# One transformer pass on eight cores: all engines' programs laid out anew, inputs in pieces on two queues, 32-row score products

## The chip, the cores and the metric

The kernel runs on one Trainium2 chip, on all 8 cores at once, with one launch. Each core computes 2 of the 16 sequences of the batch (128 tokens by 128 features each); nothing is exchanged between cores. The metric is the device time in microseconds of the slowest core. Engines are named as in the profile: PE (TensorE), DVE (VectorE), ACT (ScalarE), POOL (GpSimd), SP (SyncE, which here only issues DMAs).

## What is computed

The reference, cut to its mathematics. Every core does all of it for its own two sequences.

```python
x = rotate_pairs(x, theta, phi)                        # 4-element groups, per-sequence angles
# adapter: per-sequence expert, 128 -> 32 -> 32 -> 128, residual, LayerNorm with gamma, beta
h = gelu(x @ down_W.T + down_b)
h = where(valid, h @ expert_W[id].T + expert_b[id], h) + domain_emb[id]
x = layernorm(h @ up_W.T + up_b + x) * gamma + beta
# attention block, 16 heads of 8, with a bias per head and a key mask
scale, shift = split(silu(sin_emb(t)) @ W_ada + b_ada)
x = ln(x) * (1 + scale) + shift
p = softmax(mask(q @ k.T / sqrt(8) + attention_bias))  # 128 x 128 per head
x = x + (p @ v) @ Wo + bo
h = ln(x) * g2 + beta2
x = x + (u * sigmoid(1.702 * u)) @ W2 + b2             # u = h @ W1 + b1, 128 -> 512
# style-conditioned mixture, 8 experts 128 -> 512 -> 128, two used per token
h = instance_norm(ln(x) * ln_g + ln_b) * gamma_style + beta_style
gates = top2(softmax(h @ router_w)), renormalised
return x + sum_e gates[e] * (relu(h @ w1[e] + b1[e]) @ w2[e] + b2[e])
```

## The kernel before

Every engine's program is written out by hand, one call per step, and engines meet only through counting semaphores: an engine that waits holds up all that stands behind the wait on it. So the order of the calls at the end of each engine's block is the schedule. Step names carry the sequence (b = 0, 1), the attention step (s = 0 to 7, four heads each, four steps to a sequence) or the expert unit (n = 0 to 15, eight experts to a sequence).

**Inputs.** SP issues all loads: indices (L266), `vec_sb` with small vectors (L267), three stretches of the matrices (`mat_sb`, L268, L271, L279), `sml_sb` (L269, L280), x (L270), the mask, the attention bias of sequence 0 in 1 MB (L273), expert weights 0 to 3 (L275, 512 KB each), the bias of sequence 1, expert weights 4 to 7 (L278). About 8.5 MB in all.

**Front.** DVE reduces the rotation and time-step angles to a range of pi, ACT takes the sine; DVE picks the adapter's expert matrix, PE combines it with the up projection; two LayerNorms per sequence follow (`stats` L1040, `moments` L1044, `deviation` L1049 on DVE, then a power of -0.5 on POOL, L299). Between them PE and ACT walk through the small style network (`style_*`), five products of two columns each, with fillers (L588: products of zeros) between them. `keys` (L1086, DVE) writes the keys of a sequence as four copies, each with one head of a group of four kept. `queries` (L425, ACT) writes the queries in four pieces of 32 rows into `q_g`, zero elsewhere, so that a score product (L699) contracts over 128 rows with 96 zero ones.

**Attention.** For each step: PE adds the mask (L695) and the score product into one PSUM bank; DVE adds the bias, takes the negated row maximum (`maxima`, L1103); ACT takes the exponential (`exps`, L438); PE transposes; ACT (`turned_high`, L444) and DVE (`turned_low`, L1111) split the result into a high and a low bf16 part; PE multiplies with the values (L726 to L728), normalises through DVE, projects. Residual sums are made on DVE (L1092, L1131, L1151) and POOL (L335).

**Expert weights** are split into bf16 high and low parts while attention runs: w1 high on ACT (`weights_high`, L417), w1 low on POOL (L316), w2 high on DVE (L1215), w2 low on POOL for experts 0 and 2 (L322) and on DVE for the six others (L1221).

**Experts.** Unit n: `expert_up` (12 products of 128 columns, L802 to L804) into one of three banks, `hidden` (bias and relu; even units on ACT, L490, odd ones on DVE, L1230), `hidden_high` (ACT, L499), `hidden_low` (even units POOL, L330, odd ones DVE, L1240), `expert_down` (12 products, L819 to L821), `gated_sum` (DVE, L1250). Four buffers (`SLOTS`) hold hidden activations. The feed-forward layer, normalisations and router of sequence 1 are woven in between the units of sequence 0 (`turn_gates`, `route`, L1196 to L1211).

Of the kernel before, what the change touches and what calls it, by code (L numbers as in the profile page):

```python
# [13 lines left out]
ALU = mybir.AluOpType  # L14
# [10 lines left out]
T = NB * S  # L25
# [27 lines left out]
def table(*columns):  # L53
# [10 lines left out]
    ("angle", 2 * NB), ("offset", 3 * NB), ("freq", 1), ("sign", 1), ("iota_p", 1), ("e16", 4), ("down_b", 1),  # L64
    ("b_scale", 1), ("b_shift", 1), ("bq", 1), ("bk", 1), ("g2", 1), ("beta2", 1), ("ln_g", 1), ("ln_b", 1),
    ("hyp_b1", 1), ("hyp_b2", 1), ("sty_b1", 1), ("sty_g", 1), ("sty_b", 1), ("head4", HG),
    ("before", E * E), ("exp_b1", E * FC))

MAT, NMAT = table(
    ("adapt_w", 128), ("rep_a", A), ("ident", 128), ("down_w", A), ("hyp_w2", SH), ("sty_w1", SH // 2),  # L70
    ("W_ada", 2 * D), ("gamma_rows", D), ("beta_rows", D),
    ("Wq", D), ("Wk", D), ("Wv", D), ("Wo", D), ("bv_rows", S), ("bo_rows", D),
    ("W1", FF), ("W2", FF), ("b2_rows", D), ("router_w", E))
MID, LATE = MAT["W_ada"][0], MAT["W1"][0]

SML, NSML = table(
    ("up_w", D), ("expert_b", A), ("domain_emb", A), ("ident32", A), ("subj", SE), ("hyp_w1", SH),
    ("sty_w2", 2 * D), ("exp_b2", D), ("b1_rows", 128), ("chunk", FF))
SML_LATE = SML["exp_b2"][0]


def build(nc, xT, bias, mask, idx, vecs, mats, smls, experts, out):
    with ExitStack() as ctx:
# [9 lines left out]
        sml_sb = sb("sml_sb", [64, NSML])  # L93
        idx_sb = sb("idx_sb", [128, 3 * NB], I32)
        mask_sb = sb("mask_sb", [128, T], U8)
        x_sb = sb("x_sb", [128, 2, T])
# [7 lines left out]
        def sml(n, rows, j=0, w=None):  # L104
            return sml_sb[0:rows, SML[n][0] + j:SML[n][0] + j + (SML[n][1] if w is None else w)]
# [4 lines left out]
        warm = sb("warm", [128, 4])  # L110
        idle = sb("idle", [128, 512], BF16)

        idf = sb("idf", [128, 3 * NB])
        ang = sb("ang", [128, 3 * NB])
        turns = sb("turns", [128, 3 * NB])
        red = [sb(f"red{n}", [128, 3 * NB]) for n in range(8)]
        trig = sb("trig", [128, 3 * NB])
        signed_sin = sb("signed_sin", [128, NB])
# [60 lines left out]


        UP_BANKS = 3

        Q, K, VR = (P[3], P[7]), (P[4], P[5]), (P[6], P[6])
        CHAIN = (P[5], P[6])

# [3 lines left out]
        def score_bank(s):  # L189
            return P[s % UP_BANKS]  # L190
# [1313 lines left out]
```

## Time and profile before

| | us |
|---|---|
| median of the three timed runs | 89.6 (89.02 to 90.98) |
| the profiled execution | 87.38 |
| its span on the slowest core (core 5) | 85.4 (other cores 83.7 to 85.2) |
| PE busy | 72.0 |
| DVE busy | 66.8 |
| ACT busy | 55.6 |
| POOL busy | 31.4 |

Durations below come from the profiled execution. Its time is 1.98 us above its span (what lies ahead of the first and behind the last instruction) and 2.2 us below the median of the timed runs. "Busy" counts an instruction from start to end; on PE, and a little on the others, neighbours overlap, so the distance between starts is shorter than a duration. A span's start is 0; a time such as 22.47 is a moment on that scale.

### The profile page before, as it was taken

What the parts mean: (1) busy time and instruction counts of PE and PEld (TensorE: products, weight loads), DVE (VectorE), ACT (ScalarE), POOL (GpSimd) and SP (SyncE); (2) the same over time, 40 slices, a digit from 0 to 9 for tenths busy, and PEclk for the clock granted to TensorE, in tenths of its full rate; (3) what the DMA queues carried; (4) which work ended last, traced back from release to release, by engine and by line L of the source; (5) the groups of instructions that cost most, each with busy time, mean ns of one, the idle gap of its engine ahead of it and who ended that gap; (6) DMA issues with size and microseconds to landing.
All of it is one profiled execution on the core that took longest, in us unless ns stands there. A gap on an engine that the chain in (4) does not pass through costs nothing.

```text
span 85.4 us, 2053 instructions; the slowest of 8 cores (83.7 to 85.4 us)
## 1 busy us (share of the span) xinstructions
PE 72.0 (84%) x701; PEld 49.6 (58%) x701; DVE 66.8 (78%) x248; ACT 55.6 (65%) x142; POOL 31.4 (37%) x44
## 2 busy tenths in 40 slices
PE   4984999856994579997999999895999899959980
PEld 1324474433462174563856635495899789949860
DVE  4259439676999597489987994699989999999960
ACT  6004871639749999778923894489799379858600
POOL 7010042419995100900292244205707605513500
PEclk9999999999999995799858999999999999999999
DMA  0989999999999970000000000000000000100001
GB/s 1 95 217 305 308 294 313 303 319 357 276 347 347 316 204 12 0 0 4 8 0 0 0 0 0 0 8 0 0 0 0 8 0 0 37 1 0 0 0 35
DMA packets 2905, 8.78 MB, mean 103 GB/s; under 512 B 592, under 2 KB 976, under 8 KB 2640
## 3 DMA queue, kind: packets, MB, share of 16 engines
q1 hardware_dynamic: 2896, 8.67, 34.3%
q8 instruction: 5, 0.08, 0.4%
q14 instruction: 4, 0.03, 0.1%
HBM read 8.54 MB, written 0.13 MB: 102 GB/s over the span
## 4 chain that ended last, share of the span: by engine, by line
PE 47%; DMA 15%; DVE 15%; ACT 9%; SPq 6%; issue 5%; POOL 1%; DVEq 0%
DMA w_sb<-in_experts 15%; PE bank L699 9%; PE bank L819 5%; ACT probs L438 4%; PE bank L588 4%; PE bank L821 4%; PE bank L820 4%; PE bank L802 3%; PE bank L804 3%; PE bank L803 3%; PE bank L754 3%; PE bank L695 2%; ACT q_g L425 2%; PE bank L712 2%; DVE ff L1144 2%
## 5 line engine op out<-in xcount | busy, mean ns | idle before, releaser
L588 PE MATMUL bank<-idle 128*128 128x512 bf16 x47 | 15.8, 449 | 1.2 <-DVE idle L959 1.2
L330 POOL TENSOR_TENSOR hide_low<-hide,hide_high 128x512 bf16<-128x512 f32 x8 | 9.3, 1169 | 12.5 <-ACT hide_high L499 9.1
L819 PE MATMUL bank<-w_high,hide_high 128*128 128x128 bf16 x64 | 11.5, 219 | 1.2 <-issue 1.0
L299 POOL TENSOR_TENSOR rstd<-var,neghalf 128x1 f32<-128x1 f32 x10 | 5.8, 583 | 18.0 <-DVE var L1049 18.0
L438 ACT ACTIVATE probs<-negs,negmax 128x128 f32<-128x128 f32 x32 | 10.4, 393 | 2.5 <-DVE negmax L1103 2.5
L499 ACT ACTIVATE hide_high<-hide 128x512 bf16<-128x512 f32 x16 | 9.7, 627 | 3.3 <-DVE hide L1230 2.7
L699 PE MATMUL bank<-k_bd,q_g 128*128 128x512 f32 x16 | 9.6, 686 | 2.5 <-ACT q_g L425 1.7
L802 PE MATMUL bank<-hT_high,w_high 128*128 128x128 bf16 x64 | 11.4, 220 | 0.2 <-DVE hT_low L1183 0.2
L316 POOL TENSOR_TENSOR w_low<-w_sb,w_high 128x512 bf16<-128x512 f32 x8 | 9.3, 1185 | 6.0 <-ACT w_high L417 6.0
L821 PE MATMUL bank<-w_high,hide_low 128*128 128x128 bf16 x64 | 11.5, 219 | 0.0
L820 PE MATMUL bank<-w_low,hide_high 128*128 128x128 bf16 x64 | 11.5, 219 | 0.0
L804 PE MATMUL bank<-hT_high,w_low 128*128 128x128 bf16 x64 | 11.3, 219 | 0.0
L803 PE MATMUL bank<-hT_low,w_high 128*128 128x128 bf16 x64 | 11.3, 219 | 0.0
L490 ACT ACTIVATE hide<-bank,vec_sb 128x128 f32<-128x128 f32 x32 | 9.1, 369 | 0.5 <-PE bank L804 0.5
L1103 DVE CUSTOM_DVE_ANT_0 negs<-bank,bias_sb 128x128 f32<-128x128 f32 x32 | 7.3, 283 | 1.4 <-issue 1.4
L588 PEld LDWEIGHTS bank<-idle 128*128 128x128 bf16 x47 | 4.6, 114 | 5.4 <-issue 3.2
L819 PEld LDWEIGHTS bank<-w_high,hide_high 128*128 128x128 bf16 x64 | 6.2, 97 | 1.9 <-issue 1.6
L417 ACT ACTIVATE w_high<-w_sb 128x512 bf16<-128x512 f32 x8 | 4.9, 628 | 3.2 <-DMA w_sb<-in_experts 3.2
L802 PEld LDWEIGHTS bank<-hT_high,w_high 128*128 128x128 bf16 x64 | 6.3, 98 | 0.6 <-DVE hT_low L1183 0.5
L712 PE MATMUL bank<-mat_sb,probs 128*128 128x128 f32 x32 | 4.6, 278 | 2.0 <-DVE pT_low L1111 1.3
L1240 DVE SCALAR_TENSOR_TENSOR hide_low<-hide,hide_high 128x512 bf16<-128x512 f32 x8 | 6.3, 793 | 0.0
L1250 DVE SCALAR_TENSOR_TENSOR acc<-bank,gates,acc 128x128 f32<-128x128 f32 x16 | 5.5, 346 | 1.0 <-PE bank L821 0.7
(198 smaller groups left out, 181.2 us busy)
## 6 DMA issues: line engine op xcount, KB each, us to landing
w_sb<-in_experts SPq DMA_DIRECT2D x8, 512.0 KB, 15.6
bias_sb<-in_bias SPq DMA_DIRECT2D x2, 1024.0 KB, 13.0
mat_sb<-in_mats SPq DMA_DIRECT2D x1, 640.0 KB, 7.2
mat_sb<-in_mats SPq DMA_DIRECT2D x1, 580.0 KB, 21.9
mat_sb<-in_mats SPq DMA_DIRECT2D x1, 256.0 KB, 4.4
x_sb<-in_xT SPq DMA_DIRECT2D x1, 256.0 KB, 5.4
sml_sb<-in_smls SPq DMA_DIRECT2D x1, 192.0 KB, 20.9
sml_sb<-in_smls SPq DMA_DIRECT2D x1, 168.0 KB, 4.8
```

Source lines behind the costliest of these rows:

```text
L316: pool.tensor_tensor(w1_low[:, e, :], w_sb[:, e, 0:FF], w1_high[:, e, :], ALU.subtract).then_inc(s_w_low, 1)
L330: pool.tensor_tensor(hide_low[:, slot, :], hide[:, slot, :], hide_high[:, slot, :], ALU.subtract).then_inc(s_low_pool, 1)
L438: ins = act.activation(probs[:, b, h, :], negs[:, g, j, :], ACT.Exp, scale=-1.0, bias=negmax[:, b, h:h + 1])
L499: act.activation(hide_high[:, slot, :], hide[:, slot, :], ACT.Copy if on_act(n) else ACT.Relu).then_inc(s_high, 1)
L588: pe.matmul(bank[:, :], idle[:, 0:128], idle[:, :], start=True, stop=True)
L699: pe.matmul(score_bank(s)[:, :], q_g[:, b, g, :], k_bd[:, b, :, :].rearrange("p j k -> p (j k)"), start=False, stop=True).then_inc(s_score, 1)
L802: pe.matmul(bank[:, col], w1_high[:, e, col], hT_high[:, b, :], start=True, stop=False)
L803: pe.matmul(bank[:, col], w1_high[:, e, col], hT_low[:, b, :], start=False, stop=False)
L804: ins = pe.matmul(bank[:, col], w1_low[:, e, col], hT_high[:, b, :], start=False, stop=True)
L819: pe.matmul(down_bank(n), hide_high[:, slot, tok], w2_high[:, e, col], start=(c == 0), stop=False)
L820: pe.matmul(down_bank(n), hide_high[:, slot, tok], w2_low[:, e, col], start=False, stop=False)
L821: ins = pe.matmul(down_bank(n), hide_low[:, slot, tok], w2_high[:, e, col], start=False, stop=(c == FC - 1))
```

## The change

Nearly every line of the programs moves. What changes in substance:

1. Inputs: all constant tables lie in one flat tensor and are loaded as twelve contiguous pieces (`PIECES`), indices inside `vec`. ACT issues two of them (`early`, `sml`), SP the rest; x comes per sequence, each bias in two halves, only two experts ahead of the bias of sequence 1. The bias rows of `bv`, `bo`, `b2` are no longer loaded as 128-row tables.
2. Front: the expert choice moves from DVE to POOL; the two angle reductions are interleaved; addition of epsilon (`var`) moves from DVE to POOL (L394); silu from a table; table loads are placed by hand.
3. Queries in one piece (`q_sb`); a score product contracts over the 32 rows of its group. Bias with DVE in all steps: `ADDED` is empty, so `maxima` stands as it was.
4. Residual sums: x, the output bias, attention output and feed-forward output accumulate in one PSUM bank (`SUMS`), the DVE and POOL additions go; PE recomputes three products for it (`residual_again`), ACT copies the sum out once per sequence (`output_in`).
5. w2 low for all eight experts on POOL; six hidden buffers in place of four; units 0 to 7 use two banks, later ones three.
6. The order of all steps on PE, ACT, DVE and POOL.

The core of the diff (`...` marks what is left out):

```diff
         @block.sync
...
-            sp.dma_start(idx_sb[:, :], idx).then_inc(s_idx, 16)
-            sp.dma_start(vec_sb[:, :], vecs).then_inc(s_vec, 16)
...
+            load(sp, "vec")
+            for b in range(NB):
+                sp.dma_start(x_sb[:, b, :, :], xT[b]).then_inc(s_x[b], 16)
+            load(sp, "norm")
+            load(sp, "ada")
+            load(sp, "qkv")
...
         @block.scalar
+            load(act, "early")
+            load(act, "sml")
...
-                for g in range(GROUPS):
-                    rows = slice(g * GR, (g + 1) * GR)
-                    act.activation(q_g[rows, b, g, :], Q[b][rows, 0:S], ACT.Identity, scale=QSCALE, bias=bq_scaled[rows, :]
+                act.activation(q_sb[:, b, :], query_bank(b), ACT.Identity, scale=QSCALE, bias=bq_scaled[:, :]).then_inc(s_qT, 1)
...
-                pe.matmul(score_bank(s)[:, :], q_g[:, b, g, :], k_bd[:, b, :, :].rearrange("p j k -> p (j k)"),
+                rows = slice(g * GR, (g + 1) * GR)
+                pe.matmul(score_bank(s)[:, :], q_sb[rows, b, :], k_bd[rows, b, :, :].rearrange("p j k -> p (j k)"), start=False, stop=True
...
+            def residual_again(b):
+                pe.wait_ge(s_n3, b + 1)
+                pe.wait_ge(p_rows, 1)
+                pe.matmul(SUMS, x2T[:, b, :], ident, start=True, stop=False)
+                pe.matmul(SUMS, ones_row[:, :], both_rows[:, :], start=False, stop=False)
+                pe.matmul(SUMS, ctxT[:, b, :], mat("Wo"), start=False, stop=False)
...
             def inverse_root(n, b):
-                pool.wait_ge(s_var[n], b + 1)
+                pool.wait_ge(s_mv[n], b + 1)
+                pool.tensor_scalar(var[:, n, b:b + 1], mv[:, n, b, 1:2], IN_EPS if n == 4 else LN_EPS, None, ALU.add).then_inc(s_var[n], 1)
...
             def weights2_low(e):
-                if low_on_dve(e):
-                    return
                 pool.wait_ge(s_w2_high, e + 1)
...
-        SLOTS = 4
+        SLOTS = 6
...
+        UP_BANK = (0, 1, 0, 1, 0, 1, 0, 1, 2, 0, 1, 2, 0, 1, 2, 0)
```

How it moves instructions, at three places. First ACT, between the style network (`sty`, `style_b`, `soft`) and the first exponentials (`probs`). Before:

```order
L397 ACTIVATE sty<-bank 64x2
L417 ACTIVATE w_high<-w_sb 128x512
L403 ACTIVATE style_b<-bank,vec_sb 128x2
L404 ACTIVATE soft<-bank,vec_sb 128x2
L405 ACTIVATE soft<-bank,vec_sb 128x2
L407 ACTIVATE soft<-soft 128x2
L417 ACTIVATE w_high<-w_sb 128x512 x2
L425 ACTIVATE q_g<-bank,bq_scaled 32x128 x4
L430 ACTIVATE v_high<-bank 128x16x8
L417 ACTIVATE w_high<-w_sb 128x512
L438 ACTIVATE probs<-negs,negmax 128x128 x12
```

The same stretch of ACT in the changed kernel:

```order
L517 ACTIVATE sty<-bank,vec_sb 64x2
L523 ACTIVATE style_b<-bank,vec_sb 128x2
L524 ACTIVATE soft<-bank,vec_sb 128x2
L525 ACTIVATE soft<-bank,vec_sb 128x2
L530 ACTIVATE soft<-soft 128x2
L532 ACTIVATE soft<-soft 128x2
L541 ACTIVATE q_sb<-bank,bq_scaled 128x128
L501 ACT_TABLE_LOAD
L536 ACTIVATE w_high<-w_sb 128x512
L556 ACTIVATE probs<-negs,negmax 128x128 x8
L562 ACTIVATE pT_high<-bank 128x512 x2
```

Three of four weight casts (`w_high`) move from ahead of the first exponentials to behind step 3; the queries are one instruction; a table load stands between them and the exponentials, with the style logarithm (L532) now ahead of it.

Second POOL, from the gamma of the style network on (`w_low` is the low part of w1 at L421 and of w2 at L425; `var` and `rstd` are one inverse root). Before, from the first weight on:

```order
L316 TENSOR_TENSOR w_low<-w_sb,w_high 128x512 x4
L322 TENSOR_TENSOR w_low<-w_sb,w_high 128x512 x2
L316 TENSOR_TENSOR w_low<-w_sb,w_high 128x512 x2
L299 TENSOR_TENSOR rstd<-var,neghalf 128x1
L335 TENSOR_TENSOR z2b<-z,mat_sb 128x128
L316 TENSOR_TENSOR w_low<-w_sb,w_high 128x512 x2
```

and, later in the program of the changed kernel, the end of the weight splitting:

```order
L421 TENSOR_TENSOR w_low<-w_sb,w_high 128x512 x2
L394 TENSOR_SCALAR var<-mv 128x1
L396 TENSOR_TENSOR rstd<-var,neghalf 128x1
L421 TENSOR_TENSOR w_low<-w_sb,w_high 128x512
L394 TENSOR_SCALAR var<-mv 128x1
L396 TENSOR_TENSOR rstd<-var,neghalf 128x1
L421 TENSOR_TENSOR w_low<-w_sb,w_high 128x512
L425 TENSOR_TENSOR w_low<-w_sb,w_high 128x512
L433 TENSOR_TENSOR hide_low<-hide,hide_high 128x512
L425 TENSOR_TENSOR w_low<-w_sb,w_high 128x512
```

Weight splitting on POOL grows from 10 to 16 instructions of 512 columns; the last four stand behind the inverse root of the last norm of sequence 0 (the first `rstd` of these rows), among the first `hide_low`.

Third PE, where the style network stands against the first turned sequence (`nrm`) and the projections (`x2T`). Before:

```order
L635 MATMUL bank<-sty,mat_sb 64x2
L588 MATMUL bank<-idle 128x512 x2
L650 MATMUL bank<-emb,mat_sb 128x2 x2
L588 MATMUL bank<-idle 128x512 x2
L641 MATMUL bank<-sty,sml_sb 128x2 x2
L588 MATMUL bank<-idle 128x512 x2
L661 MATMUL bank<-mat_sb,nrm 128x128
```

Changed:

```order
L752 MATMUL bank<-wcomb,hid 128x128
L757 MATMUL bank<-onehot_s,sty_sb 64x2
L718 MATMUL bank<-idle 128x512 x2
L761 MATMUL bank<-sty,sty_sb 128x2
L718 MATMUL bank<-idle 128x512 x2
L766 MATMUL bank<-sty,mat_sb 128x2
L718 MATMUL bank<-idle 128x512 x2
L770 MATMUL bank<-sty,mat_sb 64x2
L718 MATMUL bank<-idle 128x512 x2
L790 MATMUL bank<-mat_sb,nrm 128x128
```

All of the style network now stands between the second adapter product (L752) and the first turned sequence (L790); before, its first two products came ahead of the adapter.

## Rows read from the trace of the kernel before

**Rows 1.** The page, part 1: busy time of each engine
```profile
PE 72.0 (84%) x701; PEld 49.6 (58%) x701; DVE 66.8 (78%) x248; ACT 55.6 (65%) x142; POOL 31.4 (37%) x44
```

**Rows 2.** Stretches: from:to, length, busy PE, PEld, DVE, ACT, POOL, clock, DMA
```profile
0.00:22.50 22.50, 17.94 (x91) 9.14 (x92) 13.81 (x71) 11.08 (x27) 7.90 (x18) 1.00 0.90 253
22.50:45.70 23.20, 19.85 (x166) 11.79 (x164) 19.32 (x88) 18.01 (x51) 10.02 (x10) 0.85 0.38 125
45.70:55.20 9.50, 8.73 (x46) 4.97 (x45) 7.59 (x26) 6.33 (x12) 3.01 (x7) 1.00 0.00 0
55.20:83.40 28.20, 25.47 (x401) 23.66 (x401) 26.10 (x66) 20.14 (x55) 10.44 (x10) 1.00 0.01 4
```

**Rows 3.** Timeline, first users of loads: start, length, engine, instruction [idle before, releaser]
```profile
2.35 0.17 DVE L967 CAST idf<-idx_sb 128x6 f32<-128x6 int32 x1
5.03 0.17 DVE L971 COPY ang<-vec_sb 128x4 f32<-128x4 f32 x1 [2.23 <-DMA vec_sb<-in_vecs]
6.03 0.29 POOL L294 CAST ident_bf<-mat_sb 128x128 bf16<-128x128 f32 x1 [3.97 <-DMA mat_sb<-in_mats]
15.37 0.63 ACT L417 ACTIVATE w_high<-w_sb 128x512 bf16<-128x512 f32 x1 [1.52 <-DMA w_sb<-in_experts]
```

**Rows 4.** Timeline, the moments between which the stages are measured
```profile
12.30 0.30 DVE L1040 BATCH_NORM_STATS2 st<-bank 128x6 f32<-128x128 f32 x1 [1.20 <-PE bank L627]
19.00 0.63 ACT L417 ACTIVATE w_high<-w_sb 128x512 bf16<-128x512 f32 x1 [1.39 <-DMA w_sb<-in_experts]
19.54 1.50 ACT L425 ACTIVATE q_g<-bank,bq_scaled 32x128 f32<-32x128 f32 x4
22.47 0.40 ACT L438 ACTIVATE probs<-negs,negmax 128x128 f32<-128x128 f32 x1 [0.47 <-DVE negmax L1103]
45.67 0.46 ACT L453 ACTIVATE h2T<-bank,vec_sb 128x128 f32<-128x128 f32 x1 [2.48 <-PE bank L741]
55.20 0.23 PE L802 MATMUL bank<-hT_high,w_high 128*128 128x128 bf16 x1 [0.16 <-DVE hT_low L1183]
83.03 0.35 DVE L1250 SCALAR_TENSOR_TENSOR acc<-bank,gates,acc 128x128 f32<-128x128 f32 x1 [0.20 <-PE bank L821]
```

**Rows 5.** Timeline of PE, two neighbouring products of the style network
```profile
12.20 0.27 PE L631 MATMUL bank<-sty,mat_sb 128*128 128x2 f32 x1
13.28 0.22 PE L635 MATMUL bank<-sty,mat_sb 128*64 128x2 f32 x1
```

**Rows 6.** Groups by line: busy us, mean ns | idle before, releaser
```profile
L438 ACT ACTIVATE probs<-negs,negmax 128x128 f32<-128x128 f32 x32 | 10.4, 393 | 2.5 <-DVE negmax L1103 2.5
L499 ACT ACTIVATE hide_high<-hide 128x512 bf16<-128x512 f32 x16 | 9.7, 627 | 3.3 <-DVE hide L1230 2.7 <-PE bank L821 0.4
L490 ACT ACTIVATE hide<-bank,vec_sb 128x128 f32<-128x128 f32 x32 | 9.1, 369 | 0.5 <-PE bank L804 0.5
L444 ACT ACTIVATE pT_high<-bank 128x512 bf16<-128x512 f32 x8 | 4.4, 591 | 0.3 <-PE bank L712 0.2
L299 POOL TENSOR_TENSOR rstd<-var,neghalf 128x1 f32<-128x1 f32 x10 | 5.8, 583 | 18.0 <-DVE var L1049 18.0
L425 ACT ACTIVATE q_g<-bank,bq_scaled 32x128 f32<-32x128 f32 x8 | 2.9, 358 | 0.2
L1221 DVE TENSOR_TENSOR w_low<-w_sb,w_high 128x512 bf16<-128x512 f32 x6 | 4.0, 680 | 0.0
L316 POOL TENSOR_TENSOR w_low<-w_sb,w_high 128x512 bf16<-128x512 f32 x8 | 9.3, 1185 | 6.0 <-ACT w_high L417 6.0
L380 ACT ACT_TABLE_LOAD x1 | 1.3, 1283 | 0.0
```

**Rows 7.** Timeline: one DVE instruction with POOL idle, and while POOL works
```profile
54.26 0.34 DVE L1177 TENSOR_SCALAR hT<-h3c,rstd,style_b 128x128 f32<-128x128 f32 x1 [0.45 <-POOL rstd L299]
65.11 2.40 POOL L330 TENSOR_TENSOR hide_low<-hide,hide_high 128x512 bf16<-128x512 f32 x2
65.25 1.19 DVE L1177 TENSOR_SCALAR hT<-h3c,rstd,style_b 128x128 f32<-128x128 f32 x1
```

More of the change, by code:

```diff
@@ new lines, in spans, with build @@
+def spans():
+    tables = {"VEC": (VEC, NVEC), "MAT": (MAT, NMAT), "SML": (SML, NSML), "STY": (STY, NSTY), "ROW": (ROW, NROW), "FFB": (FFB, NFFB)}
+    found, at = {}, 0
+    for name, of, first, last, rows in PIECES:
+        places, width = tables[of]
+        lo = 0 if first is None else places[first][0]
+        hi = width if last is None else places[last][0]
+        found[name] = (at, of, lo, hi, rows)
+        at += rows * (hi - lo)
+    return found, at
+SPAN, NFLAT = spans()
+def build(nc, xT, bias, mask, flat, experts, out):
@@ L759, in ff_up @@
+            def ff_up(piece):
+                b, lo, hi, bank = FF_PIECES[piece]
+                pe.wait_ge(s_piece["late"], 16)
                 pe.wait_ge(s_h2, b + 1)
-                for c in range(first, last):
-                    ins = pe.matmul(bank[:, c * S:(c + 1) * S], mat("W1", c * 128, 128), h2T[:, b, :], start=False, stop=(c == last - 1))
+                for c in range(lo, hi):
+                    ins = pe.matmul(bank[:, c * S:(c + 1) * S], mat("W1", c * 128, 128), h2T[:, b, :], start=False, stop=(c == hi - 1))
@@ L809, in expert_down @@
                 e, slot = n % E, n % SLOTS
-                pe.wait_ge(s_w2_low_dve if low_on_dve(e) else s_w2_low_pool,
-                           sum(1 for other in range(e + 1) if low_on_dve(other) == low_on_dve(e)))
+                pe.wait_ge(s_w2_low, e + 1)
                 wait_low(pe, n)
@@ L852, in _ @@
+            context(3)
+            project_v(1)
             scores(5)
+            turn_context(0)
             scores(6)
-            context(2)
+            residual(0)
+            filler(spare(1), 2)
+            attention_out(0)
+            ff_bias(0)
+            masks(7)
+            transposes(4)
             scores(7)
-            context(3)
-            transposes(4)
             transposes(5)
-            ff_bias(0)
-            turn_context(0)
+            turn_ff(0)
+            residual_again(0)
@@ L1362, in _ @@
+            route(1, 0)
+            attended_normed(1)
+            route(2, 0)
+            route(3, 0)
+            gate_weights(0)
+            gate_sum(0)
+            gate_shares(0)
+            gate_out(0)
+            hidden(1)
+            ff_gated(2)
+            ff_gated(3)
+            hidden(3)
+            hidden_low(1)
+            stats(3, 1)
+            output_base(0)
             moments(3, 1)
-            deviation(3, 1)
-            hidden(3)
+            hidden_low(3)
+            hidden(5)
@@ L1399, in _ @@
-            hidden(15)
             gated_sum(11)
-            bias_added(1)
+            hidden_low(15)
             gated_sum(12)
-            hidden_low(15)
             gated_sum(13)
```

1211 lines of the change are left out of this document (645 added, 566 removed).

## The prediction, made before the changed kernel ran

> **What bounds the kernel now.** I read the busy times first, then busy time by stretch, then the timeline at the borders of the stages, then the groups by line. No engine is full: PE is busy for 72.0, DVE for 66.8, ACT for 55.6, POOL for 31.4 of 85.4 us [rows 1]. So the bound has to be read stage by stage. I cut at four moments of the timeline [rows 4]: the first statistics at 12.30 (front), the first exponential at 22.47, the feed-forward input of sequence 0 (`h2T`) at 45.67, the first expert product at 55.20, the last gated sum at 83.03 (ending at 83.38). From there to the end of the span it is 2.0 us (the output's DMA).
>
> In the front no engine is full; it runs at the pace of arriving inputs and of short instructions that wait for one another. Right before the first exponential ACT stands still for 1.39 us because a weight cast waits for expert 2's DMA, and the four query pieces (1.50 us) queue behind it [rows 4]. In the attention stage (23.2 us) ACT is busy for 18.0, DVE for 19.3, PE for 19.9 at a granted clock of 0.85 [rows 2]: three engines near their limits that take turns waiting; the last wait is the 2.48 us in which ACT stands idle before `h2T` [rows 4]. The stretch from 45.7 to 55.2 is the serial chain of sequence 0. In the expert stage (28.2 us) DVE is busy for 26.1 and PE for 25.5 [rows 2]; DVE is the tighter one.
>
> **The change, stage by stage.** I replay the new order with durations of before, and write the expected moment beside the old.
>
> *Front, to the first statistics (12.30).* `vec` shrinks from 65.5 to 21.5 KB and goes first. The nearest rows are the 3 KB index load, used at 2.35, and `vec`, used at 5.03 [rows 3]; I take 3.4. The matrices of the adapter then need some 310 KB in flight, where 324 KB had arrived at 6.03 [rows 3]; I take 5.4. From there POOL needs `picked` (256 columns, half of the 1.19 us of 512 [rows 6], 0.6 us) and seven small steps before `chosen_weights_out` can run. Such small steps aren't in a row; from below I take the 0.17 us of a DVE one [rows 3], from above the 0.58 us of the inverse root [rows 6], and nearer to the first, 0.3 us: 2.1 us. That is 8.1; two products, two copies and the projection of x behind them add about 2.2, as before. First statistics at 10.3, 2.0 earlier. With the two bounds it would be 9.4 or 12.3 (nothing gained).
>
> *To the first exponential (22.47).* The normalisation chain itself would be ready for PE at about 14.2, but PE now walks through the style network first. One step of it with its two fillers takes 13.28 - 12.20 = 1.08 us [rows 5]. The second adapter product ends at 11.2, and four steps follow, the first two with narrower products, so I take 1.0 each: `turn_normed(0)` at about 15.1. Then products, fillers, key and query projection, `keys` (0.7 us) to 17.05. ACT meanwhile does the style tail, the queries in one piece (0.36 where it was 1.50 [rows 4, 6]), a table load of 1.28 [rows 6], one weight cast 0.63, and starts the exponentials at 18.95; scores and maxima are ready at 18.4. So 3.5 us earlier. What went: the DMA wait (1.39), three query pieces (1.1) and the 2.0 of the front; what comes back: the table load, which before stood off the path.
>
> *Attention, to `h2T(0)` (45.67).* Now ACT has in this stretch 28 exponentials at 0.325 us each (10.4 for 32), 6 `turned_high` at 0.55 (4.4 for 8) [rows 6], 3 weight casts at 0.61, and queries, values and context at 0.3: 9.1 + 3.3 + 1.8 + 1.2 = 15.4 us. Four more exponentials, four of the casts and three query pieces have moved out of it or gone. PE needs about the same: 7 scores of 0.85 us, seven masks, 24 transposes, four contexts, projections and 24 short fillers, about 16.5 us at full clock. DVE loses the low parts of w2 (six of 0.68, 4.0 us in all [rows 6]). I add 1.4 us for turns of waiting, where before there were 5.2 (23.2 less ACT's 18.0 [rows 2]): `h2T(0)` at 35.75, 9.9 earlier. This is the largest term. If all of the old waits stayed, it would be 39.6, 6.1 earlier.
>
> *To the first expert product (55.20).* The feed-forward layer and two norms of sequence 0 took 9.5 us. The addition of `x` and the residuals inside PSUM takes 0.3 us twice off the DVE chain; its price, `residual_again`, three products of PE at `h2T(0)`'s side, lies beside the inverse root. Against it, two remaining exponentials (1.3 us) stand ahead of the gate on ACT, the inverse roots of norms 3 and 4 stand behind weight splittings of 1.19 us on POOL, and the addition of epsilon comes to POOL. At the last step, `mixture_in`, a weight splitting starts on POOL just before it, and that costs DVE time: the same instruction took 0.34 us with POOL idle and 1.19 us when POOL had begun a 512-column instruction 0.14 us before [rows 7]. So 10.35 us, expert product at 46.1. I add 0.9 us for waits of this kind that the replay does not see: 47.0, 8.2 earlier.
>
> *Expert stage (28.2).* ACT had 20.1 us of work [rows 2]; it gets `ff_in`, the gates and two copies, about 1.9 more. DVE had 26.1 and gets the rest of sequence 1's attention, about 1 more. POOL gets three splittings of w1 and w2 more (3.6 us) ahead of and among its `hidden_low`, and works without a break for some 8 us, while DVE runs `route` and `gate_*` of sequence 0, six instructions that read SBUF only. Six hidden buffers in place of four loosen the waits of ACT. I take 29.2 us. Bounds: PE's 25.5 of [rows 2], and 28.2 plus six stalls of 0.85, 33.3.
>
> *32-row score products.* The moving side has 512 columns as before, so I price them as before. The bias stays on DVE; that edit is worth nothing.
>
> **The sum.** Last gated sum 83.38 - 8.2 + 1.0 = 76.2, span 78.2, 7.2 less than 85.4. The profiled execution took 87.38, so it would become 80.2; the median of the timed runs stands 2.2 above it, so 82.4.
>
> **A rule against the change.** The stall of [rows 7] decides how much of POOL's new work is free. The Trainium skill's page "SBUF — State Buffer", section "SBUF: two separate sides", says that DVE and GpSimd share a port pair as an exclusive lock: a DVE instruction with two SBUF inputs, or in a two-port mode, waits out the whole GpSimd instruction that holds it. This trace agrees: 1.19 against 0.34 us. By that rule all of the DVE instructions that read SBUF alone would be exposed while POOL splits weights.
>
> **The rivals.**
> *The lock bites (0.17).* POOL's 512-column instructions grow from 18 to 24, nearly without gaps from 17 to 55 us. On DVE some 24 instructions read SBUF only in that time (eight casts, `hT`, `hT_low`, `route`, `gates`). The sum holds two stalls. With eight on the path it is 82.4 + 6 x 0.85 = 87.5. For it: [rows 7]. Against it: most of the attention's DVE work reads PSUM.
> *Slower than before (0.03, the other side).* The same lock, if after every stall POOL takes the port again before the next dependent DVE instruction. It decides from (91.4 - 82.4) / 0.85 = 11 extra stalls on the path, and gives 92 to 94.
> *More is gained (0.15).* If the six buffers let the expert stage close up to PE's 25.5 us plus the feed-forward products, 26 in all, it is 82.4 - 3.2 = 79.2.
> *PE's clock (0.12).* In the attention stage the granted clock is 0.85 [rows 2]. A mean of 0.85 between 2.4 and 1.2 GHz is 30% of 23.2 us at half rate. PE is now as full as ACT there; the same share of 17 us costs 17 x 0.15 = 2.5 us: 84.9.
> *The changes don't arrive (0.03 within 2%).* The front gains nothing (12.3) and attention keeps its 5.2 us of waits: 82.4 + 2.0 + 3.8 = 88.2, within 2% of 89.6.
>
> **How the numbers follow.** The forecast, 80.5 to 84.3, holds 0.50; the rest is above. About 2% is what a measurement here can tell from no change (87.8 to 91.4). Faster takes forecast, gain, clock and most of the lock: 0.92; within 2% 0.05; slower 0.03. The range 79.0 to 87.5 leaves out half of each outer case.
>
> **What would show it.** In the profile after: first statistics near 10.3, first exponential near 19, `h2T(0)` near 36, first expert product near 47, a last stage of 29 us. The front step is wrong if POOL's small steps take over 0.4 us; the style step, if PE reaches the first turned sequence before 14.5; the attention step, if ACT idles over 3 us in it; the lock, by mean durations of `route`, `gates` and the casts far over before's. The prediction falls if the attention stage is as long as before.

## The result, and the profile after

| | before | changed | ratio, 95% interval |
|---|---|---|---|
| median of the timed runs | 89.31 us (87.80 to 90.98) | 100.2 us (99.85 to 100.44) | 1.133 [1.113, 1.154] |
| profiled execution | 87.38 | 99.85 | |
| its span, slowest core | 85.4 | 98.1 | |

The change makes the kernel 13% slower, where 8% faster was forecast. Ratios are of undisturbed runs alone, without those in which one die was slower than the other at a lower clock, and so are not the quotients of the medians. The page of the changed kernel, part 1, the rows of PE and of its granted clock in part 2, and the chain that ended last:

```profile
PE 91.4 (93%) x730; PEld 66.1 (67%) x730; DVE 59.1 (60%) x218; ACT 52.6 (54%) x138; POOL 43.4 (44%) x72
...
PE   5989999999999999999999877999999959999990
...
PEclk9997555559759985555557955555559999999999
...
PE 80%; DVE 6%; POOL 4%; ACT 3%; issue 2%; DMA 2%; DVEq 0%; POOLq 0%
```

Against [rows 1], DVE, ACT and POOL did about what the change gave them (59.1 where 66.8 was, 52.6 where 55.6 was, 43.4 where 31.4 was), while PE's busy time grew from 72.0 to 91.4 us with 29 more matmuls. Read the third row under the second: PE is full in most slices and, in half of all slices, the clock stands at five or six tenths. The same on all eight cores:

```profile
core 0: 98.1 us, clock 0.739
...
core 3: 92.4 us, clock 0.797
...
core 5: 93.1 us, clock 0.798
...
die 0 (median of its cores): 97.2 us, clock 0.754
die 1 (median of its cores): 96.7 us, clock 0.754
```

Busy time by stretch (from:to, length, busy PE, PEld, DVE, ACT, POOL, clock, DMA share, GB/s), first at the borders of the stages, so that each row answers to one of [rows 2], then at rounder places:

```profile
0.00:10.16 10.16, 8.51 (x38) 4.35 (x39) 5.30 (x35) 5.43 (x10) 6.11 (x24) 0.92 0.75 177
10.16:23.23 13.07, 13.07 (x46) 6.97 (x46) 6.08 (x23) 4.41 (x14) 5.90 (x13) 0.54 0.96 300
23.23:45.69 22.46, 22.46 (x133) 13.27 (x131) 13.61 (x76) 14.47 (x42) 8.69 (x10) 0.70 0.32 110
45.69:60.62 14.93, 13.49 (x98) 10.69 (x98) 7.46 (x21) 7.24 (x18) 7.61 (x10) 0.61 0.00 1
60.62:96.10 35.48, 33.86 (x419) 30.82 (x419) 26.67 (x65) 21.05 (x58) 15.05 (x16) 0.82 0.01 4
...
10.00:20.00 10.00, 10.00 (x34) 5.49 (x34) 4.62 (x16) 2.35 (x11) 3.81 (x12) 0.50 0.96 294
...
40.00:50.00 10.00, 10.00 (x33) 5.96 (x32) 3.91 (x18) 3.27 (x9) 3.35 (x4) 0.50 0.01 2
60.00:70.00 10.00, 9.82 (x58) 8.33 (x59) 5.12 (x16) 4.04 (x13) 5.28 (x6) 0.50 0.01 2
```

A clock of 0.50 is 1.2 GHz, of 1.00 2.4 GHz. The moments of [rows 4], in the timeline of the changed kernel (start, length, engine, instruction, idle before):

```profile
10.16 0.30 DVE L1212 BATCH_NORM_STATS2 st<-bank 128x6 f32<-128x128 f32 x1 [1.44 <-PE bank L752]
...
16.72 0.42 PE L790 MATMUL bank<-mat_sb,nrm 128*128 128x128 f32 x1
...
23.23 0.40 ACT L556 ACTIVATE probs<-negs,negmax 128x128 f32<-128x128 f32 x1 [0.98 <-DVE negmax L1258]
...
45.69 0.45 ACT L572 ACTIVATE h2T<-bank,ff_half 128x128 f32<-128x128 f32 x1
...
60.62 0.27 PE L956 MATMUL bank<-hT_high,w_high 128*128 128x128 bf16 x1
...
95.74 0.35 DVE L1397 SCALAR_TENSOR_TENSOR acc<-bank,gates,acc 128x128 f32<-128x128 f32 x1 [0.32 <-PE bank L974]
```

The first moment is where it was predicted (10.16 against 10.3); from there every stage is late: the first exponential by 4.3 us, attention by another 5.7 (22.5 long, not 16.8), the chain to the experts by 3.7, the expert stage by 6.3 (its last sum ends at 96.09). And the score products themselves, by form (duration min/median/max in ns):

```profile
L857 PE MATMUL bank<-k_bd,q_sb x16: 587/712/1217, 20.9 to 43.1; 32*128 32x512 f32 x16
```

At full clock such a product takes 587 ns, as long as one on 128 rows, and at half clock 1217. So the form costs nothing by itself. The question of the study: is it what takes the clock down, or do the new order and its pauses do it? One part is answered by the rows above: the clock is at 0.50 from 10 to 20 us, and the first score product starts at 20.9. The low clock that delays the first exponential by 4.3 us can't come from the score products.

### The profile page after: what moved, and what is told of

The parts are those of the page before. It is cut to its first block, busy times and chain, and to the rows that moved or that the text cites. A ratio compares the mean times of both kernels' runs of the same rounds, so it can differ in the third digit from the quotient of the medians.

```text
span 98.1 us, 2110 instructions; the slowest of 8 cores (92.4 to 98.1 us)
## 1 busy us (share of the span) xinstructions
PE 91.4 (93%) x730; PEld 66.1 (67%) x730; DVE 59.1 (60%) x218; ACT 52.6 (54%) x138; POOL 43.4 (44%) x72
## 4 chain that ended last, share of the span: by engine, by line
PE 80%; DVE 6%; POOL 4%; ACT 3%; issue 2%; DMA 2%; DVEq 0%; POOLq 0%
PE bank L857 10%; PE bank L718 8%; PE bank L868 6%; PE bank L956 4%; PE bank L915 4%; PE bank L958 4%; PE bank L957 4%; PE bank L908 4%; PE bank L843 3%; PE bank L972 3%; PE bank L922 3%; PE bank L974 3%; PE bank L973 3%; DMA vec_sb<-in_flat 2%; PE bank L820 2%
## 5 line engine op out<-in xcount | busy, mean ns | idle before, releaser
L425 POOL TENSOR_TENSOR w_low<-w_sb,w_high 128x512 bf16<-128x512 f32 x8 | 9.3, 1167 | 16.6 <-DVE w_high L1365 16.6
L718 PE MATMUL bank<-idle 128*128 128x128 bf16 (+1 forms) x58 | 13.9, 392 | 1.2 <-DVE idle L1121 1.2
L957 PE MATMUL bank<-hT_low,w_high 128*128 128x128 bf16 x64 | 13.5, 243 | 0.0
L958 PE MATMUL bank<-hT_high,w_low 128*128 128x128 bf16 x64 | 13.5, 243 | 0.0
L613 ACT ACTIVATE hide<-bank,mat_sb 128x128 f32<-128x128 f32 x32 | 9.1, 367 | 5.7 <-PE bank L958 5.7
L857 PE MATMUL bank<-k_bd,q_sb 32*128 32x512 f32 x16 | 10.1, 828 | 0.0
L421 POOL TENSOR_TENSOR w_low<-w_sb,w_high 128x512 bf16<-128x512 f32 x8 | 9.3, 1174 | 0.2 <-ACT w_high L536 0.2
L562 ACT ACTIVATE pT_high<-bank 128x512 bf16<-128x512 f32 x8 | 4.8, 597 | 7.7 <-PE bank L868 7.7
L868 PE MATMUL bank<-mat_sb,probs 128*128 128x128 f32 x32 | 7.3, 379 | 0.0
L868 PEld LDWEIGHTS bank<-mat_sb,probs 128*128 128x128 f32 x32 | 5.5, 196 | 2.5 <-ACT probs L556 2.3
L957 PEld LDWEIGHTS bank<-hT_low,w_high 128*128 128x128 bf16 x64 | 7.1, 110 | 0.1
## 6 DMA issues: line engine op xcount, KB each, us to landing
w_sb<-in_experts SPq DMA_DIRECT2D x8, 512.0 KB, 15.4
```

Of the source, the lines that this page charges most:

```text
L421: pool.tensor_tensor(w1_low[:, e, :], w_sb[:, e, 0:FF], w1_high[:, e, :], ALU.subtract).then_inc(s_w_low, 1)
L718: pe.matmul(bank, idle[:, 0:128], idle[:, 0:bank.shape[1]], start=True, stop=True)
L857: pe.matmul(score_bank(s)[:, :], q_sb[rows, b, :], k_bd[rows, b, :, :].rearrange("p j k -> p (j k)"), start=False, stop=True).then_inc(s_s ...
L868: ins = pe.transpose(turned_bank(s)[:, j * S:(j + 1) * S], probs[:, b, g * HG + j, :], ident)
L957: pe.matmul(bank[:, col], w1_high[:, e, col], hT_low[:, b, :], start=False, stop=False)
L958: ins = pe.matmul(bank[:, col], w1_low[:, e, col], hT_high[:, b, :], start=False, stop=True)
```

## Experiments: which part lowers the clock

The two theories. **R (rows)**: score products that use only part of PE's rows don't keep the clock up. **O (order; "theory F", fillers, in the expectations)**: the new order leaves PE too thin in some places, whatever the products' form. A filler is a product of zeros on the whole array that only keeps PE busy. The times of the kernel before, on the same chip as each group of runs, had medians of 87.61, 87.35, 87.41 and 87.34 us.

**The changed kernel with 128-row score products (a_rows128).** The query is zero-padded in four pieces as before; nothing else moves.

```diff
+            pool.memset(q_g[:, :, :, :], 0.0).then_inc(p_zero, 1)
...
-                act.activation(q_sb[:, b, :], query_bank(b), ACT.Identity, scale=QSCALE, bias=bq_scaled[:, :]).then_inc(s_qT, 1)
+                for g in range(GROUPS):
+                    rows = slice(g * GR, (g + 1) * GR)
+                    ins = act.activation(q_g[rows, b, g, :], query_bank(b)[rows, :], ACT.Identity, scale=QSCALE, bias=bq_scaled[rows, :])
+                ins.then_inc(s_qT, 1)
...
-                pe.matmul(score_bank(s)[:, :], q_sb[rows, b, :], k_bd[rows, b, :, :].rearrange("p j k -> p (j k)"), start=False, stop=True
+                pe.matmul(score_bank(s)[:, :], q_g[:, b, g, :], k_bd[:, b, :, :].rearrange("p j k -> p (j k)"), start=False, stop=True
```

> The changed kernel with one part undone: queries again in four 32-row pieces with zeros around them, so that each score product contracts over 128 rows. Order, inputs and fillers stay. In the changed kernel PE is busy without a break for most of 9 to 55 us, at the lower of its two clocks (1.2 GHz) for most of it. Theory R (rows): a product over 32 rows does not hold the clock as one over 128 does. Then the granted clock rises where scores stand (20 to 45 us) from about 0.66 to 0.85 or more, its mean from 0.74 to 0.85 at least, and the time falls from 100.2 to 90 to 94 us. Theory F (fillers): the new order has too little dense filler work, whatever the rows of the scores. Then the mean clock stays under 0.80, and the time stays at 98 to 102 us, with up to 2 us more for the query pieces.

Measured: 90.31 us, ratio 1.032 [1.024, 1.040]. The expected 90 to 94 us of theory R. Ten of the 13% are gone, although ACT has four query pieces to do in place of one. Core 0, busy time by stretch:

```profile
20.00:25.00 5.00, 4.93 (x51) 3.76 (x50) 3.75 (x22) 4.56 (x15) 0.81 (x2) 1.00 1.03 349
25.00:30.00 5.00, 4.15 (x57) 3.04 (x55) 3.46 (x12) 4.91 (x13) 3.62 (x4) 1.00 0.93 309
30.00:35.00 5.00, 5.00 (x26) 3.01 (x25) 3.70 (x26) 4.19 (x15) 3.87 (x5) 1.00 0.04 16
...
46.80:55.00 8.20, 8.20 (x51) 6.84 (x52) 4.17 (x12) 3.56 (x11) 5.01 (x5) 0.50 0.01 2
55.00:62.00 7.00, 7.00 (x70) 6.48 (x70) 4.79 (x11) 4.15 (x11) 2.29 (x3) 0.72 0.00 0
```

The attention stage now runs at 1.00, on the other cores too from 28 us on. What is left is a low stretch around the start of the expert stage on every core and, on all cores but this one, the low stretch in the front: the first exponential comes at 18.9 us here and at 21.4 to 25.8 on the seven others. Core 1:

```profile
9.00:25.00 16.00, 15.51 (x50) 8.51 (x49) 6.56 (x28) 7.22 (x19) 6.54 (x15) 0.50 0.98 295
```

**The kernel before with 32-row score products (b_rows32).** The mirror image: the old order, only the form (and one query piece for four).

```diff
-                pe.matmul(score_bank(s)[:, :], q_g[:, b, g, :], k_bd[:, b, :, :].rearrange("p j k -> p (j k)"),
+                pe.matmul(score_bank(s)[:, :], q_sb[rows, b, :], k_bd[rows, b, :, :].rearrange("p j k -> p (j k)"),
```

> The kernel before with one part of the change alone: one query instruction per sequence and score products over 32 rows. Order and fillers stay. Theory R: the granted clock falls in the attention stage (20 to 45 us) from 0.85 to 0.7 or less, and the time rises by 3 to 8 us although ACT has six instructions less. Theory F: the clock stays as it was (mean 0.96 to 0.98), and the time falls by 1 to 2 us, the price of the query pieces on ACT.

Measured: 98.25 us (93.87 to 99.42), 10.6 more than the kernel before; lowest against lowest run it is 6.8 (93.87 and 87.05). 3 to 8 us were expected. Stretches of the run of 93.87 on its slowest core, and behind them the same stretch of the kernel before:

```profile
0.00:20.00 20.00, 16.36 (x83) 7.96 (x83) 11.93 (x63) 8.72 (x21) 4.58 (x15) 1.00 0.88 249
20.00:35.00 15.00, 14.76 (x30) 5.97 (x30) 8.69 (x43) 7.05 (x21) 6.69 (x6) 0.54 0.70 240
```

```profile
20.00:35.00 15.00, 12.19 (x67) 6.99 (x68) 12.74 (x61) 12.70 (x36) 7.91 (x7) 0.90 0.76 247
```

Full clock up to the first scores at 20 us, then 0.54 with PE busy for 14.76 of 15 us, where the old kernel had 0.90. One part of the diff, put alone into the old kernel, costs 7 to 11 us, and taken out of the new one it gives back 10. Theory R holds on both orders.

**Three times the fillers, 32-row products kept (a_fill3)**, all of them in this manner:

```diff
-            filler(P[7][:, :], 9)
+            filler(P[7][:, :], 14)
...
-            filler(spare(1), 8)
+            filler(spare(1), 24)
```

> The changed kernel with more filler products on PE: 14 in place of 9 at the start, 4 in place of 2 (512 columns) at each of the five places of the front, three times as many (128 columns) at each of the six places of the attention stage. Nothing else changes; this adds about 24 us at 1.2 GHz or 12 us at 2.4 GHz of filler if none of it fell into waits. Theory F: the mean clock rises from 0.74 to 0.85 or more, first of all between 9 and 30 us, and the time falls below 98 us. Theory R: dense fillers raise the clock only around themselves; the time stays at 98 to 106 us.

Measured: 101.68 us, ratio 1.160 [1.147, 1.172]. Mean clocks rise to 0.81 to 0.87, from 0.74 to 0.80, and the time does not fall. The clock rises mostly in the front: `h2T(0)` comes at 42.9 to 47.8 us on the eight cores, against 41.0 to 48.6, and the clock is 0.50 again at 40 to 50 us, behind the scores of sequence 1.

**The kernel before without its 27 later fillers (b_nofill)**, which stand around the first projections and around the feed-forward layer of sequence 0; such lines go:

```diff
-            filler(P[5], 2)
...
-            filler(P[0], 4)
```

> The kernel before without its 29 fillers behind the adapter (those at the start and the three pairs among the adapter's products stay). Both theories expect a lower clock in the stages that lose them. Theory F: it falls to 0.5 to 0.6 from about 15 us to 55 us, as in the changed kernel, and the time is 96 to 102 us. Theory R: with 128-row scores left, the clock keeps 0.8 or more between 20 and 45 us, and falls only between 45 and 55 us; the time is 90 to 95 us.

Measured: 89.66 us in only two timed runs (88.79 and 90.54), 2 us more than the kernel before; both theories had expected more. Slowest core of the run of 88.79:

```profile
15.00:25.00 10.00, 7.22 (x16) 3.75 (x17) 6.24 (x26) 5.76 (x17) 5.88 (x8) 0.54 0.99 332
25.00:50.00 25.00, 20.93 (x182) 13.57 (x180) 23.25 (x99) 20.93 (x54) 8.89 (x10) 0.98 0.22 74
50.00:60.00 10.00, 8.80 (x55) 7.91 (x56) 6.28 (x21) 5.86 (x16) 3.31 (x7) 0.50 0.00 0
```

So the clock falls here with 128-row products too, at and behind the two places where the fillers stood and PE now waits. From 25 to 50 us, where the scores are, it holds, as theory R said. But 20 us at half clock cost that kernel only 2 us, since PE had room (it waits for others in 2.8 of the first 10 us of them). How dear a low clock is depends on how full PE is; the new kernel's PE has no room.

**Is it a matter of dose? 64 rows (a_rows64), and 32 rows with everything else equal (a_rows32z).** Both keep the four zero-padded query pieces of a_rows128; only the slice that the product reads differs.

```diff
-                pe.matmul(score_bank(s)[:, :], q_g[:, b, g, :], k_bd[:, b, :, :].rearrange("p j k -> p (j k)"), start=False, stop=True
+                half = slice(g // 2 * 64, g // 2 * 64 + 64)
+                pe.matmul(score_bank(s)[:, :], q_g[half, b, g, :], k_bd[half, b, :, :].rearrange("p j k -> p (j k)"), start=False, stop=True
```

> The changed kernel with 64-row score products: the query split and zero-padded as in a_rows128, but each product reads only the half of the rows in which its 32 lie. Same columns, same instructions, same work on ACT as a_rows128; only the rows that each of the 8 products uses are halved. Theory R (the clock follows how many rows of the array work): between the two, 93 to 97 us, with the clock at 0.5 for part of the attention stage. Rival T (it is the switch to a smaller tile that costs, or only the 32-row form): 100 as with 32 rows, or 90 as with 128.

> The exact counterpart of a_rows64 and a_rows128: query zero-padded in four pieces, score products of 32 rows. a_rows64 took 107.0 us against 100.2 of the changed kernel, which has 32 rows but the query in one piece. Theory D (dose: the fewer rows, the lower the clock): 107 or more, so that the 7 us come from the four pieces on ACT. Rival T (any product on less than the full 128 rows loses the clock alike; the rest is from disturbed runs): 101 to 107, the same as a_rows64.

Measured: 107.0 us with 64 rows (102.81 to 108.86), 104.67 with 32 (104.25 to 105.87), 90.31 with 128. There is no dose to be seen between 32 and 64: half of the rows is as bad as a quarter, and the two ranges overlap. The row of 64 rows on core 4, the row of 32 rows on the same core, and of 128:

```profile
L862 PE MATMUL bank<-k_bd,up_t x16: 589/908/1219, 22.2 to 48.1; 64*128 64x512 f32 x16
```

```profile
L862 PE MATMUL bank<-k_bd,up_t x16: 587/692/1217, 22.1 to 46.6; 32*128 32x512 f32 x16
```

```profile
L862 PE MATMUL bank<-k_bd,up_t x16: 592/592/697, 19.6 to 36.7; 128*128 128x512 f32 x16
```

The expectation of 93 to 97 us fell. What stands is narrower than a theory of dose: with score products on the whole array these programs keep the clock in the attention stage, with those on 32 or 64 rows they do not. Whether the idle rows do this or the array's working in smaller tiles, these runs can't tell. Nor do they explain why a_rows32z takes 4.5 us more than the changed kernel: three more query pieces of 0.36 us for each sequence are 2.2 of them at most, the rest is open.

## Experiments: the rest of the loss

a_rows128 is still 3% over the kernel before. In it every core pauses ahead of the router product of sequence 0 (0.64 to 1.40 us), and the clock is low around it. The experiments below took the pause for the cause. The trace is less clear: on core 0 the clock falls in the pause, on the seven others before it, 1.7 to 3.4 us ahead of the router product. On core 1 it falls at 49.8 us; from 46.9 to 48.8 us its products are narrow ones (context products of 9 columns, a bias of 4 rows), and no wait since 46 us is longer than 0.19 us:

```profile
49.17 0.33 PE L932 MATMUL bank<-mat_sb,nrm 128*128 128x128 f32 x1 [0.19 <-DVE nrm L1226]
...
53.20 0.60 PE L936 MATMUL bank<-mat_sb,hT 128*128 128x8 f32 x2 [0.64 <-DVE hT L1316]
```

```profile
49.80:56.60 6.80, 5.62 (x36) 4.62 (x35) 4.78 (x14) 2.50 (x8) 6.10 (x8) 0.50 0.02 4
```

**Small fillers in that pause: with 128 rows (c_pause), with the changed kernel's 32 (a_pause), with a fuller front (c_pause_front).**

```diff
             turn_context(1)
+            filler(P[0][:, 0:128], 2)
             attention_out(1)
+            filler(P[0][:, 0:128], 5)
             router(0)
```

> The changed kernel with 128-row score products (as a_rows128) and seven more fillers of 128 columns in the pause before the router product of sequence 0: two ahead of the output projection of sequence 1, five behind it, on PSUM bank 0, which is free there. In a_rows128 every core pauses there (PE busy 1.06 to 1.74 us of 2 in two or three stretches) and the clock is 0.50 for some 10 us right behind it, in the first expert products. Theory P (the pause is what lowers it): granted clock 1.00 from 45 to 62 on all cores, expert stage (first expert product to last gated sum) 29 to 31 us instead of 31 to 35, time 86 us or less. Rival W (the clock falls for what was done in 36 to 45, the 48 context products of 9 columns and the 1-row and 4-row products): clock still 0.50 in the first 8 us of the expert stage, time 89 to 91.

> The changed kernel itself, 32-row score products, with the seven fillers of c_pause alone. Theory R and P together: the clock is already low from the scores of sequence 1 (0.50 at 40 to 50) so that the fillers find it low; they end the low stretch earlier at best: 97 to 100 us. Rival (the pause alone was the loss): 90 or less.

> As c_pause, and with 12 instead of 9 fillers at the start and 3 instead of 2 behind each of the style network's steps. In a_rows128 the first exponential is at 18.9 on core 0, whose clock record shows no fall, and at 23.0 to 25.8 on cores 1, 5, 6 and 7, where the fillers of 512 columns take about twice as long. Theory F (the front runs slow where PE is not full enough): first exponential 19.5 to 20.5 on all cores (0.2 us more for each style step), spread of the cores under 1 us, time 1 to 3 us below c_pause. Rival: the fillers lengthen the style chain by more than the clock gives back, first exponential 21 or later on all cores, time as c_pause or over it.

Measured: c_pause 89.75 us, ratio 1.019 [1.008, 1.031]; a_pause 100.15; c_pause_front 86.77. The 86 of theory P for c_pause did not come, the 89 to 91 of rival W did. The timeline of PE (c_pause_front, core 1) shows how little the fillers filled:

```profile
45.48 0.44 PE L723 MATMUL bank<-idle 128*128 128x128 bf16 x5
47.03 0.38 PE L936 MATMUL bank<-mat_sb,hT 128*128 128x8 f32 x1 [1.12 <-DVE hT L1318]
```

Five fillers of 128 columns last 0.44 us together and 1.12 us of pause remain: the experiment was mis-sized and could not test its theory. The same holds for a_pause (100.15 against 100.2). The front part did what it said on six of eight cores: first exponential at 19.2 to 19.8 us, where a_rows128 had 18.9 to 25.8.

**Fillers of 512 columns in the pause (d_held), and the same with 32-row products (d_held32).** The front is that of c_pause_front.

```diff
+            filler(P[0][:, :], 1)
             turn_style(0)
             residual(1)
             turn_context(1)
+            filler(P[0][:, :], 2)
             attention_out(1)
+            filler(P[0][:, :], 5)
             router(0)
```

> The changed kernel with 128-row score products, the front's fillers of c_pause_front (12, and 3 behind each style step), and this time fillers of 512 columns in the pause before the router product: 1 ahead of the turn of the style input, 2 ahead of the output projection of sequence 1, 5 behind it. The seven fillers of c_pause had 128 columns and came to 0.28 + 0.1 us of PE time, so that the pause stayed at 1.12 us there; these come to some 1.7 us. Theory P (the pause lowers the clock): pause before the router under 0.4 us, granted clock 1.00 from 42 to 62 us on most cores, expert stage 29 to 31 us, time 81 to 84 us, faster than the kernel before. Rival W (the 9-column context products and the 1-row and 4-row products lower it): pause gone, clock still 0.50 right behind, time 86 to 88.

> d_held with each score product cut from 128 to the 32 rows in which its query lies, everything else the same instructions, the zero-padding and its four pieces on ACT too. The price of the score products' form by itself, with every other pause filled. Theory R (a product that uses a part of the rows does not keep the clock up, whatever stands around it): 8 to 14 us more than d_held, clock 0.5 behind each row of scores. Rival (scores of 32 rows hurt only together with the unfilled pauses): within 3 us of d_held.

Measured: d_held 86.49 us (84.57 to 86.89; kernel before 87.41), d_held32 97.77 (96.71 to 99.47). With the pauses filled like this the score products' form alone costs 11.3 us (8 to 14 expected). For d_held itself theory P had 81 to 84 us and rival W 86 to 88; the median is W's. And d_held splits in two groups of cores, 2 to 5 at clock 1.00 with 78.7 to 79.0 us, and 0, 1, 6 and 7 with 84.5 to 84.7:

```profile
core 1: 84.7 us, clock 0.940
core 2: 78.7 us, clock 1.000
```

Core 2, timeline of PE at the router, and stretches at its own stage borders:

```profile
45.23 1.24 PE L723 MATMUL bank<-idle 128*128 128x512 bf16 x5
46.80 0.39 PE L936 MATMUL bank<-mat_sb,hT 128*128 128x8 f32 x2 [0.33 <-DVE hT L1319]
47.13 0.23 PE L961 MATMUL bank<-hT_high,w_high 128*128 128x128 bf16 x1
```

```profile
19.40:36.30 16.90, 15.98 (x137) 10.96 (x135) 12.82 (x76) 15.44 (x46) 9.65 (x10) 1.00 0.62 210
36.30:47.10 10.80, 10.28 (x105) 7.37 (x103) 8.57 (x22) 7.09 (x18) 7.54 (x10) 1.00 0.00 1
47.10:76.80 29.70, 28.12 (x419) 25.86 (x418) 26.57 (x65) 20.89 (x58) 15.51 (x17) 1.00 0.02 4
```

On this core and on 3, 4 and 5 the pause is 0.33 us and the clock stays at 1.00, although the narrow context products are all there: by themselves they don't bring it down. On the other four cores it went as rival W has it: no pause is left ahead of the router product, and the clock falls at 47.7 to 48.2 us. A filler closes a pause and also puts a product of the whole array between narrow ones; which of the two holds the clock these runs don't separate.

The same four cores had fallen once before, at 10.2 to 10.7 us, behind the adapter's products, most of which use a part of the array. Core 0 waits there, core 1 (second fence) does not, and both fall:

```profile
6.96 0.38 PE L746 MATMUL bank<-x,mat_sb 128*32 128x128 f32 x2 [0.33 <-DVE x L1181]
```

```profile
5.00:10.00 5.00, 5.00 (x31) 3.00 (x29) 2.33 (x12) 3.08 (x9) 3.67 (x11) 1.00 0.99 229
10.00:17.00 7.00, 7.00 (x21) 3.03 (x21) 3.46 (x13) 1.95 (x4) 3.19 (x8) 0.53 0.97 313
```

So pauses don't explain the fall in the front either. The kernel before stands still there for 1.24 us on its core 0 (at 5.8 to 7.1 us) and keeps 1.00; it has three pairs of fillers of 512 columns among the adapter's products, the new order has none.

**Six single fillers more (e_held)**, four in the adapter's stage, two around the first context products of sequence 1, such as:

```diff
             adapter_residual(0)
+            filler(P[7][:, :], 1)
             combined()
```

> d_held with six single fillers of 512 columns more: four in the adapter's stage (behind the adapter bias product, ahead of the combined weights, behind the embedding products, ahead of the first style product) and two around the first context products of sequence 1. In d_held four cores never left the full clock and spanned 78.7 to 79.0 us; the other four fell to 0.52 to 0.57 at 10 to 15 us, behind pauses of 0.46, 0.33 and 0.26 us in the adapter stage, and again to 0.77 to 0.82 at 45 to 50, and spanned 84.5 to 84.7. Theory P (these pauses start the fall): all or nearly all cores at clock 1.00 up to 60 us, spans 79 to 80.5 (up to 0.5 us for fillers on the adapter's path), time 81 to 83 us, ratio to the kernel before 0.93 to 0.95. Rival (which cores fall is not set by these pauses): some cores still at 84 to 85, time 86 to 87, ratio 0.98 to 1.00.

Measured: 83.24 us (83.07 to 83.39), ratio **0.954 [0.951, 0.958]**, a little above the expected 81 to 83 (0.93 to 0.95). It is the one version that is clearly faster than the kernel before. Three of its cores:

```profile
core 0: 80.6 us, clock 1.000
...
core 3: 81.6 us, clock 0.979
...
core 7: 81.4 us, clock 0.979
```

All eight cores are at 1.00 from 8 to 46 us; three then fall for some 3.5 us. The fillers in the adapter's stage and those among the context products came in one run, so their shares are not known apart. The first exponential comes at 20.6 to 21.5 us, where d_held's four full-clock cores had 19.4 to 19.8: what the fillers cost on the path. What they give back is larger, since the slowest core sets the time.

## Why the prediction was wrong, point by point

Beside each predicted moment: the changed kernel (core 0), and core 2 of d_held, where the same order ran at full clock from start to end, with 128-row products, queries in four pieces, more fillers in the front and the pause filled.

| moment | predicted | changed | d_held, core 2 |
|---|---|---|---|
| first statistics | 10.3 | 10.16 | 9.56 |
| `turn_normed(0)` | 15.1 | 16.72 | 14.07 |
| first exponential | 18.95 | 23.23 | 19.44 |
| `h2T(0)` | 35.75 | 45.69 | 36.26 |
| first expert product | 47.0 | 60.62 | 47.13 |
| end of the last gated sum | 76.2 | 96.09 | 76.71 |
| span | 78.2 | 98.1 | 78.7 |

- **The step that failed: "The moving side has 512 columns as before, so I price them as before."** As a duration it holds (587 ns against 592). As a cost it does not: from the first score products on, the clock falls to 0.50 again and again while PE is full, and everything on PE then takes up to twice as long. It is 10.6 us by medians in the old order (6.8 by the lowest runs, b_rows32), 9.9 in the new (a_rows128), 11.3 with the pauses filled (d_held32). The term stood at nothing because only the duration of the instruction itself was looked at.
- **The rival on PE's clock named the right engine and place, not the cause, and had the wrong size.** It took the old kernel's 0.85 share for the new one and came to 2.5 us, at a chance of 0.12. The clock was 0.54, 0.70, 0.61 and 0.82 in the four stages behind the first statistics, which are longer than predicted by 4.4, 5.7, 3.7 and 6.3 us, together the 20 us by which the span misses; on a core at 1.00 throughout (last column) 0.5 us is left. 84.9 stands where 100.2 was measured.
- **"PE needs about ... 16.5 us at full clock"** in the attention stage: right as a sum (16.0 in d_held) and beside the point, since nothing in it asked whether the clock would be full. The same for the front, where the changed kernel is at 0.50 before any score product, and for the stretch around the router product. This second part of the loss is the difference between a_rows128 and e_held, 1.032 and 0.954 of the kernel before. That full-array fillers remove it is shown; whether pauses or narrow products cause it is not.
- **Front.** Right to 0.14 us, in part by luck: `chosen_weights_out` ran at 6.90 us, not 8.1 (POOL had its index at 2.82 us where 3.4 was assumed), but from there to the first statistics it took 3.3 us, not 2.2. POOL's small steps took 0.19 to 0.33 us where 0.3 was assumed. The style step, taken at 1.0 us, took 1.1 to 1.3 at the half clock (16.72 instead of 15.1).
- **The attention stage**, the largest term: 16.8 us predicted from the work of ACT and 1.4 us of waits; 16.8 in d_held, core 2, with ACT busy for 15.44 (15.4 predicted). It was there to be had, 6.4 us against the old stage. In the changed kernel it is 22.46, and ACT is busy for 14.47 of them: the stage is PE's, no longer ACT's.
- **To the experts and the expert stage**: 11.25 and 29.2 predicted, 10.9 and 29.6 at full clock, 14.9 and 35.5 in the changed kernel.
- **The lock between DVE and POOL** (its rival had 0.17) was not the cause. The eight weight casts on DVE took 425 ns each in the changed kernel, 540 before. It does bite once on the path: `hT` in d_held, core 2, lasts 1.10 us while POOL splits weights, not 0.34 [rows 7]; the predicted stage holds one such stall.
- **The rivals' other side.** "Slower than before" stood at 0.03 and hung on the lock alone. The clock could have led there too, had its price been bounded from above: PE's 16.5 us of work in attention at half rate are 33, 16 more than the 16.8 predicted, which gives 98.6.

In the Trainium skill, "TensorE: Matmul & The Clock Gate", section "Part 1: The HAM clock gate", says that the hardware sets the clock by how busy PE has been. The trace agrees in b_nofill, where PE was busy for 7.22 of 10 us and the clock fell to 0.54. But the changed kernel's PE was busy for 10.00 of 10.00 us at 0.50, and that of d_held's core 1 for 5.00 of 5.00 us right before its fall. In these runs the busy time that a profile prints does not tell whether the clock holds, and a full row of nines is no sign that it will.

## What to carry to other kernels

Don't narrow a product to part of PE's rows because it "does the same columns": zero-pad the stationary side to the full array if the product stands in a stretch that PE bounds, and read the clock row under the busy row before believing a sum of PE durations. Price a reordering of a kernel that is near PE's limit twice, at full and at half clock, and look for the stretches in which PE waits or has only narrow products. Fillers there must be long enough: seven of 128 columns changed little (89.75 against 90.31 us), eight of 512 held the clock on four of eight cores, six single ones more on nearly all. And check the clock of every core, not of the slowest alone.

## What the runs showed of the hardware that was not expected

- With score products that use 32 or 64 of 128 rows the clock falls although PE is busy without a break (0.50 for 10 us at a time); with 128 rows, partly zeros, it holds through the attention stage. 64 rows are no better than 32 (107.0 and 104.67 us).
- A fall once begun lasts through dense full-array work: in a_rows128, core 0, 8.2 us of the expert stage at 0.50 with PE busy for all of them.
- Cores that run the same program fall or stay: four cores of d_held at 1.00 and 78.7 to 79.0 us, four at 0.94 and 84.5 to 84.7. Waits for inputs don't tell the groups apart (core 1 had none from 5 to 10 us and fell); the cause is open. The slowest sets the time, so the margin has to hold on all eight.
- The record of the clock can miss a low stretch at the start: a_rows128, core 5, shows 1.00 up to 50 us, but its score products take up to 1222 ns and its first exponential comes at 25.8 us, 7 later than on core 0. So does d_held, core 1: 1.00 from the start, while its twelve start fillers take 5.30 us and those of core 2 4.35.
